# An audio tower on one core: norm and routing stages with a buffer per batch, rows that carry their destination, and three slots for expert weights

## Chip, cores and metric

One NeuronCore of a Trainium2 chip runs the whole program in one launch. The metric is the time of an execution on the device in microseconds (us), as the median of several runs. The profile is one further execution, taken by the hardware profiler. Engines: PE is TensorE (matmul), PEld its weight load, DVE is VectorE, ACT is ScalarE, POOL is GpSimd, SP is SyncE, which here only issues DMAs.

## What is computed

Two layers on 8 sequences of 750 tokens with 128 channels: a token front end, a bidirectional Mamba block, a top-1 mixture of experts, attention with gates, and a top-2 mixture of experts, each with a residual. The parts that matter here, cut:

```python
def _block(x, fw, bw, ln_g, ln_b):            # mamba, end
    out = (f + b) * 0.5
    out = (out - mu) * rsqrt(var + 1e-05) * ln_g + ln_b
    return silu(out) + x
...
def _L0_ffn_ref(x, Wr, br, W1, b1, W2, b2):   # 8 experts, top 1
    routes = argmax(softmax(xt @ Wr + br))
    # each token: y = gelu(xt @ w1 + b1) @ w2 + b2 of its expert
...
def _L1_ffn_ref(x, ln_g, ln_b, w_r, b_r, W1, b1, W2, b2):  # top 2
    topk_vals, topk_idx = top_k(einsum('btd,de->bte', h, w_r) + b_r, 2)
    gates = softmax(topk_vals)
    mixed = sum(expert(topk_idx)(h) * gates)
    return x + mixed
...
h = h + _L0_attn_ref(_layernorm(h), ...)      # mamba
h = h + _L0_ffn_ref(_layernorm(h), ...)
h = h + _L1_attn_ref(_layernorm(h), ...)
h = h + _L1_ffn_ref(_layernorm(h), ...)
```

## The kernel before

Nine stages follow each other, each closed by a barrier of all engines: tok, mamba, n0, f0, n1, attn, n2, f1, sum. At a stage's end POOL resets the stage's semaphores one by one (`Mem.clear`, L71 to L74).

`stage_norm` (L832) is n0, n1 and n2. It goes over 8 batches of 750 tokens, each as 6 tiles of 125 tokens (partitions) by 128 channels. Its work is cut into parts, and `skewed` writes out for each engine a list of (lag, part): in step s the engine does each part for batch s - lag, in the order of the list. So the order of an engine's queue is fixed, and the lags say how far apart in steps two parts of one batch lie. In n0, for DVE before the change: add_both of lag 0 (L1078, the two directions of Mamba), first_stats 1, find_slots 5, last_apply 3 (L161 is the helper that normalises), choose 4, first_apply 1, second_stats 2. POOL: root (L1241, var to the power -0.5) of the first norm with lag 1, bend (L1245 and L1247, gamma and beta) 1, root of the second norm 2, send 5. PE transposes the sum (L958) and the normalised rows (L967) and makes the router's logits (L976) and the prefix sums for positions (L986, L987). ACT copies what PE made and stores the residual.

`choose` (L1127 to L1157) takes the best expert or the best two of each token from the logits, `find_slots` (L1165 to L1176) gives each row its place in the buffer `xs` of its expert, and `send` (L1254) scatters the rows with indirect DMAs from POOL, one for each tile of 125 rows: 6 per batch in n0 and 12 in n2, where each row goes to two experts. A row has 132 columns: 128 channels, and in four more the token, the first choice and the two gates. The rows lie in `xn`, which has 3 slots; so `last_apply` and `find_slots` of batch b wait on `sent` for the rows of batch b - 3 to have landed:

```python
if top:
    dve.wait_ge(sent[b % NX], SENDS * (b // NX))
ln_apply(nc, xn[:, b % NX, :, 0:D], x[:, b % NB], ...).then_inc(xn_ready, 1)
```

n1 has no routing: it adds the experts' output `y` (L1088), normalises, and stores the rows transposed for the attention. Its loads come on SP's queue (L940 h, L944 y).

`stage_moe` (L1272) is f0 (19 tiles) and f1 (31 tiles). A tile is 512 rows of one expert. Its weights are loaded raw and split in two parts, a high half by ACT (L1424) and the remaining low half by POOL (L1526), since a product is made of three passes. Per tile: PE transposes the rows (L1354), four units of `up` (L1365), each with gelu (L1433) and high (L1439) on ACT and low (L1475) on DVE, then `down` (L1377) three units later, take_y (L1445), a transpose back (L1387), `give_y` on DVE (L1503 for top 2 with the gate, L1505 for top 1) which makes `ys`, and on POOL four indirect DMAs (L1539) that send the results to their tokens. `aim` (L1477 to L1495) works out on DVE, from the row's extra columns and the tile's table, the destination `dest` of each row and its gate. POOL's order in tile i is: wait and split both weights of tile i + 2, wait for `ys` of tile i, send it. DVE does `give_y` of tile t - 2 after `low` of the first unit of tile t.

Mamba blanks the buffers `xs` with rows of zeros on ACT's DMA queue.

Of the kernel before, what the change touches and what calls it, by code (L numbers as in the profile page):

```python
# [5 lines left out]
ALU = mybir.AluOpType  # L6
# [13 lines left out]
CAP = 6144  # L20
TS = 512
ROW = 132
# [8 lines left out]
def table_tiles(nc, ctx, top):  # L31

    n = tiles_of(top)
    return [ctx.enter_context(nc.sbuf_tensor(f"table{top}_{k}", [128, w], dt))
            for k, w, dt in (("at", 2 * n, mybir.dt.int32), ("count", n, F32), ("expert", n, F32), ("order", n, F32))]

class Mem:  # L40
# [301 lines left out]
def stage_mamba(nc, a, xln_s, brow_s, mix_s, blank_s):  # L342
# [19 lines left out]
    with ExitStack() as ctx:  # L362
# [25 lines left out]
        blanks = [x.rearrange("(s p a r) c -> s p a (r c)", s=SEQS, p=128, a=4) for x in blank_s]  # L388
# [213 lines left out]
        def _(act):  # L602
            act.wait_ge(w_loaded, 16 * N_W)
            act.wait_ge(zero_made, 1)
# [108 lines left out]
            act.wait_ge(blanked, 16 * 2 * SEQS)  # L713

        @block.gpsimd
        def _(pool):
            make_identity(nc, pool, ident, ident_made)
            nc.gpsimd.memset(zero[:], 0.0).then_inc(zero_made, 1)
            nc.gpsimd.memset(pick_f[:], 0.0).then_inc(pick_made, 1)
# [112 lines left out]
def stage_norm(nc, a, stage, h_in, res_s, keep=None, xT_s=None, xs_s=None, mixed=None, y_in=None, affine=None, top=0, scatter=()):  # L832
# [10 lines left out]
    with ExitStack() as ctx:  # L843
        m = Mem(nc, ctx, stage)
        LN = 1 + (mixed is not None or affine is not None)
        NB, NX = 4, 3
        NTL = tiles_of(top) if top else 0
        p = "f0_" if top == 1 else "f1_"
        ident = m.sb("ident", [128, 128])
# [4 lines left out]
        h = m.sb("h", [T, NB, NT, D])  # L854
        y0 = m.sb("y0", [T, 2, NT, D])
        fb = m.sb("fb", [D, 2, 2, L])
        both = m.sb("both", [D, 2, L])
        xt = m.sb("xt", [T, 2, NT, D])
        g = m.sb("g", [T, NB, NT, D])
        xn = m.sb("xn", [T, NX, NT, ROW])  # L860
        xT = m.sb("xT", [D, 2, L])
        stats = m.sb("stats", [T, NB, 2, NT, 6])
        mv = m.sb("mv", [T, NB, 2, NT, 2])
        var_eps, rstd = m.sb("var_eps", [T, NB, 2, NT]), m.sb("rstd", [T, NB, 2, NT])
# [3 lines left out]
        tok_i, tok = m.sb("tok_i", [T, B, NT], mybir.dt.int32), m.sb("tok", [T, B, NT])  # L868
# [5 lines left out]
        mask = m.sb("mask", [T, 2, NT, E])  # L874
        both_masks = m.sb("both_masks", [T, NT, E])
# [13 lines left out]
        h_loaded = [m.sem(f"h_loaded{s}") for s in range(NB)]  # L889
        y_loaded = [m.sem(f"y_loaded{s}") for s in range(2)]  # L890
        fb_loaded = [m.sem(f"fb_loaded{s}") for s in range(2)]
# [4 lines left out]
        xn_ready, turned_back, xT_ready = m.sem("xn_ready"), m.sem("turned_back"), m.sem("xT_ready")  # L896
# [3 lines left out]
        sent = m.adopt(scatter[0:NX])  # L900
        dve_step = m.sem("dve_step")
        stored = [m.sem(f"stored{s}") for s in range(NB)]
        xT_stored = [m.sem(f"xT_stored{s}") for s in range(2)]
        N_W = (4 if affine is not None else 2 if mixed is not None else 0) + (2 if top == 1 else 0)
        SENDS = 16 * NT * max(top, 1)
# [15 lines left out]
        def _(sp):  # L921
            if mixed is not None:
                sp.dma_start(gamma[:], rows(a["attn_ln_g"], T)).then_inc(w_loaded, 16)
                sp.dma_start(beta[:], rows(a["attn_ln_b"], T)).then_inc(w_loaded, 16)
            if affine is not None:
                sp.dma_start(vec[:, 0:1], col(affine[0])).then_inc(w_loaded, 16)
                sp.dma_start(vec[:, 1:2], col(affine[1])).then_inc(w_loaded, 16)
            if top:
                sp.dma_start(wr[:], a[p + "Wr"]).then_inc(w_loaded, 16)
                sp.dma_start(br[:], rows(a[p + "br"], T)).then_inc(w_loaded, 16)  # L930
            for b in range(B):
                if mixed is not None:
                    if b >= 2:
                        sp.wait_ge(both_ready, b - 1)
                    for d in range(2):
                        sp.dma_start(fb[:, b % 2, d], mixed[2 * b + d]).then_inc(fb_loaded[b % 2], 16)
                if b >= NB:
                    sp.wait_ge(stored[b % NB], 16 * (b // NB))
                    sp.wait_ge(xn_ready, b - NB + 1)
                sp.dma_start(h[:, b % NB], tiles(h_in[b])).then_inc(h_loaded[b % NB], 16)  # L940
                if y_in is not None:
                    if b >= 2:
                        sp.wait_ge(y_added, b - 1)
                    sp.dma_start(y0[:, b % 2], tiles(y_in[b * L:(b + 1) * L])).then_inc(y_loaded[b % 2], 16)  # L944
# [1260 lines left out]
```

## Time and profile before

| | us |
|---|---|
| median of 3 runs | 4557.67 (4557.49 to 4558.57) |
| profiled execution | 4567.2 |
| its span, first to last instruction | 4565.5 |
| stages from the start of the span | tok 0, mamba 192.0, n0 1890.1, f0 2123.4, n1 2369.2, attn 2479.9, n2 3868.2, f1 4151.5, sum 4528.3 |

Over the span PE is busy 71%, DVE 72%, POOL 57%, ACT 51%. A timeline row gives the start in us, the duration in us, engine, line and operation, what it writes and reads, how many there are, and in brackets how long the engine idled before it and what released it. An operation that waits on something is released by the last of what it waited for.

### The profile page before, as it was taken

Reading aid. Unit: us, or ns where it says so; the run is one execution under the profiler, and the core shown is the slowest. Engines: PE = TensorE matmul, PEld = TensorE weight load, DVE = VectorE, ACT = ScalarE, POOL = GpSimd, SP = SyncE. Lnnn points to the kernel's source line nnn. Section 1 sums busy time; section 2 is a strip of 40 time slices with the busy share of each in tenths; the row PEclk is TensorE's granted clock in tenths of the full one; section 3 lists DMA queues with packets and bytes.
Section 4 is the critical chain, followed back from the end, with each engine's and each line's share of the span. In section 5 each row is a group of like instructions: output and inputs, shape, how many; then the busy total and the mean of one; then the engine's idle time right before and its main releaser. Section 6 shows DMA issues by size and latency. Waiting matters only on the chain. (4 is left out here: it accounts for less than half of the span.)

```text
span 4565.5 us, 57766 instructions
## 1 busy us (share of the span) xinstructions
PE 3242.4 (71%) x13088; PEld 2134.9 (47%) x13088; DVE 3281.3 (72%) x7081; ACT 2334.2 (51%) x4447; POOL 2622.0 (57%) x2938
## 2 busy tenths in 40 slices
PE   3388888888888888423742799998998997114663
PEld 2134444443333443223531477777787786113552
DVE  5489899999999999753532587777778786533664
ACT  2155555555554555202630577777778785004673
POOL 1155555555555555454542779778778864354553
PEclk6588899988988999655865799999999999556887
DMA  1133333333333333312213000000000000112224
GB/s 56 63 105 97 106 103 94 93 95 104 107 98 92 106 103 97 98 54 61 89 56 105 4 5 8 12 6 11 8 8 9 8 8 11 51 39 73 89 90 143
DMA packets 210306, 292.54 MB, mean 64 GB/s; under 512 B 30675, under 2 KB 162451, under 8 KB 209972
## 3 DMA queue, kind: packets, MB, share of 16 engines
q1 hardware_dynamic: 141780, 187.49, 14.7%
q10 hardware_dynamic: 50272, 82.63, 4.9%
q0 software_dynamic: 17920, 18.93, 1.5%
q14 instruction: 242, 1.98, 0.1%
q8 instruction: 92, 1.51, 0.1%
HBM read 183.63 MB, written 109.08 MB: 64 GB/s over the span
## 5 line engine op out<-in xcount | busy, mean ns | idle before, releaser
L739 POOL TENSOR_TENSOR mb_dbu<-mb_du,mb_bb 128x375 f32<-128x375 f32 x1024 | 934.1, 915 | 737.5 <-DVE mb_hs L820 635.3
L592 PE MATMUL mb_py<-mb_hc,mb_ident 128*128 128x375 f32 x2048 | 949.4, 568 | 225.6 <-DVE mb_hc L812 115.5
L703 ACT ACTIVATE mb_da<-mb_dt,mb_a_neg 128x375 f32<-128x375 f32 x1024 | 585.6, 575 | 650.4 <-DVE mb_hs L820 632.8
L592 PEld LDWEIGHTS mb_py<-mb_hc,mb_ident 128*128 128x128 f32 x2048 | 377.1, 210 | 539.0 <-DVE mb_hc L812 339.6
L812 DVE TENSOR_TENSOR mb_hc<-mb_hs,mb_cb 128x375 f32<-128x375 f32 x1024 | 534.9, 524 | 50.2 <-PE mb_cb L581 49.7
L2096 POOL TENSOR_TENSOR at_pr<-at_pr,at_gs 125x750 f32<-125x750 f32 x384 | 551.9, 1437 | 30.3
L820 DVE TENSOR_TENSOR_SCAN mb_hs<-mb_da,mb_hs,mb_dbu 128x375 f32<-128x375 f32 x512 | 507.9, 992 | 45.8 <-ACT mb_da L703 45.3
L820 DVE TENSOR_TENSOR_SCAN mb_hs<-mb_da,mb_dbu 128x375 f32<-128x375 f32 x512 | 474.8, 930 | 19.4 <-issue 14.6
L2015 DVE TENSOR_REDUCE at_mx<-at_sc 125x1 f32<-125x750 f32 x384 | 357.9, 932 | 153.2 <-PE at_sc L1801 152.5
L2007 DVE TENSOR_TENSOR at_plo<-at_pt,at_phi 125x375 fp32r<-125x375 f32 x768 | 384.1, 541 | 71.1 <-ACT at_phi L1902 65.2
L1813 PE MATMUL at_pt<-at_ident,at_pr 125*125 125x125 f32 x2304 | 354.8, 289 | 28.4 <-DVE at_plo L2007 14.2
L1902 ACT ACTIVATE at_phi<-at_pt 125x375 fp32r<-125x375 f32 x768 | 337.0, 485 | 41.8 <-PE at_pt L1813 32.5
L1813 PEld LDWEIGHTS at_pt<-at_ident,at_pr 125*125 125x125 f32 x2304 | 302.6, 188 | 117.1 <-DVE at_plo L2007 53.3
L1912 ACT ACTIVATE at_pr<-at_sc,at_nm 125x750 f32<-125x750 f32 x384 | 342.7, 892 | 4.7 <-DVE at_nm L2019 4.1
L1365 PE MATMUL f_up<-f_xh,f_w 128*128 128x512 f32 x600 | 219.5, 483 | 166.1 <-POOL f_w L1526 156.9
L1539 POOL DMA_INDIRECT y<-f_ys,f_dest x200 | 207.8, 1039 | 224.2 <-DVE f_ys L1503 109.5
L1475 DVE TENSOR_TENSOR f_lo<-f_raw,f_hi 128x512 fp32r<-128x512 f32 x200 | 166.7, 837 | 208.6 <-ACT f_hi L1439 207.5
L967 PE MATMUL n_pb<-n_ident,n_xn 125*128 125x125 f32 x144 | 36.2, 423 | 380.5 <-DVE n_xn L161 378.6
L1801 PE MATMUL at_sc<-at_khh,at_q 128*125 128x376 f32 x768 | 297.6, 387 | 9.2 <-issue 7.1
L1824 PE MATMUL at_po<-at_phi,at_v 125*128 125x376 f32 x768 | 270.4, 352 | 0.5 <-ACTq L1949 0.5
L1801 PE MATMUL at_sc<-at_kll,at_q 128*125 128x376 f32 x768 | 258.4, 336 | 0.0
L1824 PE MATMUL at_po<-at_plo,at_v 125*128 125x376 f32 x768 | 258.4, 336 | 0.0
(255 smaller groups left out, 6373.9 us busy)
## 6 DMA issues: line engine op xcount, KB each, us to landing
mb_bb<-brow SPq DMA_DIRECT2D x128, 750.0 KB, 5.2
xs<-mb_zero ACTq DMA_DIRECT2D x32, 1584.0 KB, 5.8
f_wraw<-in_f_W SPq DMA_DIRECT2D x50, 512.0 KB, 3.3
f_xr<-xs SPq DMA_DIRECT2D x50, 264.0 KB, 3.2
n_h<-h SPq DMA_DIRECT2D x24, 375.0 KB
h<-n_h ACTq DMA_DIRECT2D x24, 375.0 KB
mb_xs<-xln SPq DMA_DIRECT2D x16, 375.0 KB, 5.6
mix<-mb_ost ACTq DMA_DIRECT2D x32, 187.5 KB, 1.9
```

The source lines that it names most:

```text
L592: nc.tensor.matmul(py[:, c, 0:H], ident[:], hc[:, j % 4], start=(n == 0), stop=(n == D_STATE - 1)).then_inc(summed, 1)
L703: nc.scalar.activation(da[:, j % 2, 0:H], dt[:, d, c, k * H:(k + 1) * H], ACT.Exp, scale=a_neg[:, d, c, n:n + 1]).then_inc(da_ready, 1)
L739: nc.gpsimd.tensor_tensor(dbu[:, j % 4], du[:, d, c, k * H:(k + 1) * H], bb[:, g % 4, n % BN], ALU.mult).then_inc(dbu_ready, 1)
L812: nc.vector.tensor_tensor(hc[:, j % 4], hs[:, n, c], cb[:, j // 2 % 2, k:k + H], ALU.mult).then_inc(hc_ready, 1)
L820: nc.vector.tensor_tensor_scan(hs[:, n, c], da[:, j % 2, 0:H], dbu[:, j % 4], 0.0 if k == 0 else hs[:, n, c, H - 1:H], ALU.mult, ALU.add). ...
L1801: last = nc.tensor.matmul(sc[u % 2][0:T, g, 0:W], q2[:, hd % 2, k * T:(k + 1) * T], kk[:, hd % 2, g * (L - W):g * (L - W) + W], start=(p = ...
L1813: last = nc.tensor.transpose(pt[0:T, g, jk * T:(jk + 1) * T], pr[:, u % 3, (3 * g + jk) * T:(3 * g + jk + 1) * T], ident[0:T, 0:T])
L1824: last = nc.tensor.matmul(po[:, 0:W], v[:, vp, jk, hd], part[:, gi % 2, jk], start=(jk == 0 and p == 0), stop=(jk == NT - 1 and p == 1))
L1912: nc.scalar.activation(split(pr[:, u % 3]), src, ACT.Exp, bias=nm[:, u % 4:u % 4 + 1], scale=SCALE, accum_out=rs[:, u % 4:u % 4 + 1]).then ...
L2007: nc.vector.tensor_tensor(plo[dst], pt[0:T, g, 0:3 * T].rearrange("p (k t) -> p k t", k=3), phi[dst], ALU.subtract).then_inc(lo_ready, 1)
L2015: nc.vector.tensor_reduce(mx[:, c:c + 1], src, mybir.AxisListType.XY, ALU.max).then_inc(maxed, 1)
L2096: nc.gpsimd.tensor_tensor(pr[:, u % 3], pr[:, u % 3], gs[:, c:c + 1].to_broadcast([T, L]), ALU.mult).then_inc(scaled, 1)
```

## The change

1. `Mem.clear` clears each run of consecutive semaphore numbers with one instruction.
2. `stage_norm`: `h`, `xn`, `slot` and the first and second statistics have a buffer per batch, and `fb`, `y0` and `xt` three. The waits on `sent`, on the residual's store and on `turned_back` for a free slot are gone; `sent` is waited for at the stage's end alone. The lags are new: each part lies one step behind the part that feeds it, and the lists are in another order. In n0 `last_apply` has lag 4, choose 5, find_slots 6, send 7. In n2 these are 3, 4, 5, 6, in n1 the last is 2. The weights' loads move from SP's queue to ACT's. In n2 ACT copies the rows for the second choice.
3. Rows have 130 columns: 128 channels, destination, gate. A row for the second choice is a row of its own with its own destination. Blank rows carry the mark `SKIP` as their destination (one more memset and two more stores in mamba). `aim` is gone from the mixture of experts; `give_y` copies the destination and multiplies by the gate column. The tables that the norm stage hands over shrink to expert and first row.
4. `stage_moe`: three slots for weights, four for rows and biases, three for `ys`. ACT splits the weights of tiles 0 and 1 ahead of everything, and from then on, in units 0 and 2 of tile t, the two of tile t + 1; SP's order is rows, weights, bias.

```diff
@@ Mem.clear
-        for s in self.sems:
-            self.nc.gpsimd.sem_clear(s)
+        nums = sorted(s.num for s in self.sems)
+        at = 0
+        for i in range(len(nums)):
+            if i + 1 == len(nums) or nums[i + 1] != nums[i] + 1:
+                self.nc.gpsimd.sem_clear(range(nums[at], nums[i] + 1))
+                at = i + 1
@@ stage_norm
-        NB, NX = 4, 3
+        APPLY = 2
+        SECOND = 3 if mixed is not None else 2
+        LAST = SECOND + 1 if LN == 2 else 2
-        xn = m.sb("xn", [T, NX, NT, ROW])
+        xn = m.sb("xn", [T, B, R, NT, ROW])
...
             def last_apply(b):
-                if b >= NX:
-                    dve.wait_ge(turned_back, b - NX + 1)
-                    if top:
-                        dve.wait_ge(sent[b % NX], SENDS * (b // NX))
...
+            if top:
+                parts.append((LAST + 2, find_slots))
+            parts.append((LAST, last_apply))
+            if top:
+                parts.append((LAST + 1, choose))
+            if LN == 2:
+                parts += [(APPLY, first_apply), (SECOND, second_stats)]
             if mixed is not None:
                 parts.append((0, add_both))
             parts.append((1, first_stats))
-            if top:
-                parts.append((5, find_slots))
-            parts.append((3, last_apply))
-            if top:
-                parts.append((4, choose))
-            parts.append((1, first_apply))
-            if LN == 2:
-                parts.append((2, second_stats))
...
+            parts = []
+            if top:
+                parts.append((LAST + 3, send))
             if mixed is not None:
-                parts.append((1, bend))
+                parts.append((APPLY, bend))
             if LN == 2:
-                parts.append((2, lambda b: root(b, 1)))
-            if top:
-                parts.append((5, send))
+                parts.append((SECOND, lambda b: root(b, 1)))
+            parts.append((1, lambda b: root(b, 0)))
@@ stage_moe, ACT
-            split_w(0, 0)
-            split_w(0, 1)
+            for i in range(2):
+                split_w(i, 0)
+                split_w(i, 1)
             take_x(0)
...
+                if u % J == 0 and 0 < u // J and u // J + 1 < NTL:
+                    split_w(u // J + 1, 0)
                 if u % J == 1 and u // J + 1 < NTL:
                     take_x(u // J + 1)
-                if u % J == 2 and u // J + 1 < NTL:
-                    split_w(u // J + 1, 0)
-                if u % J == 3 and u // J + 1 < NTL:
+                if u % J == 2 and 0 < u // J and u // J + 1 < NTL:
                     split_w(u // J + 1, 1)
@@ stage_moe, DVE
             def give_y(i):
+                dve.wait_ge(x_loaded[i % 4], 16 * (i // 4) + 16)
...
+                nc.vector.tensor_copy(dest[:, i % 3].unsqueeze(2), xr[:, i % 4, :, D:D + 1])
                 dve.wait_ge(y_turned, i + 1)
@@ stage_moe, POOL
-            split_w(0, 0)
-            split_w(0, 1)
-            split_w(1, 0)
-            split_w(1, 1)
+            for i in range(3):
+                split_w(i, 0)
+                split_w(i, 1)
             for i in range(NTL):
-                if i + 2 < NTL:
-                    split_w(i + 2, 0)
-                    split_w(i + 2, 1)
                 pool.wait_ge(ys_ready, i + 1)
...
+                if i + 3 < NTL:
+                    split_w(i + 3, 0)
+                    split_w(i + 3, 1)
```

## Rows read from the trace of the kernel before

**Rows 1.** Windows by stage (n0, f0, n1, n2, f1): length, engines' busy us, PEclk, DMA share, GB/s.

```profile
1890.10:2123.40 233.30, 52.60 (x224) 47.98 (x224) 119.05 (x606) 20.31 (x25) 117.58 (x88) 0.50 0.26 67
2123.40:2369.20 245.80, 164.03 (x608) 126.05 (x608) 114.27 (x153) 139.36 (x229) 129.52 (x117) 0.78 0.25 75
2369.20:2479.90 110.70, 12.02 (x48) 8.97 (x48) 35.56 (x169) 6.37 (x8) 11.42 (x10) 0.50 0.38 111
3868.20:4151.50 283.30, 39.47 (x176) 37.23 (x176) 111.43 (x670) 9.46 (x16) 137.56 (x121) 0.50 0.17 45
4151.50:4528.30 376.80, 247.56 (x992) 190.37 (x992) 221.13 (x435) 248.52 (x404) 205.98 (x189) 0.83 0.28 83
```

**Rows 2.** By line, L73: the clears of the program, then those ending n0.

```profile
L73 POOLq EVENT_SEMAPHORE_RANGE_CLEAR  x284: 37/38/47, 190.4 to 4565.2; - x142
...
L73 POOLq EVENT_SEMAPHORE_RANGE_CLEAR  x45: 37/38/47, 2119.9 to 2123.1; - x45
```

**Rows 3.** Timeline of n0: first send, one last_apply, last send.

```profile
1970.30 1.44 POOL L1254 DMA_INDIRECT xs<-n_xn,n_slot  x1 [0.25 <-issue]
...
2008.72 1.63 DVE L161 TENSOR_SCALAR n_xn<-n_h,n_mv,n_rstd 125x128 f32<-125x128 f32 x6 [9.00 <-DMA xs<-n_xn,n_slot]
...
2114.37 1.19 POOL L1254 DMA_INDIRECT xs<-n_xn,n_slot  x1 [0.30 <-issue]
```

**Rows 4.** By line, L1254, n0 and n2: ns minimum, median, maximum; who waited.

```profile
L1254 POOL DMA_INDIRECT xs<-n_xn,n_slot x144: 1185/1187/1444, 1970.3 to 4142.3; - x144
...
  DVE n_xn L161: 142.4, 10
```

**Rows 5.** Waits of n0: us in total, times, longest.

```profile
DVE n_lg L1127 <- PE n_lgp L976: 28.4, 8, 3.9
```

**Rows 6.** Groups of n0 by line and shape, POOL: busy us, mean ns, idle before.

```profile
L1241 POOL TENSOR_TENSOR n_rstd<-n_var_eps,n_mhalf 125x6 f32<-125x6 f32 x16 | 24.6, 1537 | 31.0 <-DVE n_var_eps L155 30.2
...
L1245 POOL TENSOR_TENSOR n_g<-n_g,n_gamma 125x768 f32<-125x768 f32 x8 | 18.9, 2366 | 55.3 <-DVE n_g L161 55.3
L1247 POOL TENSOR_TENSOR n_g<-n_g,n_beta 125x768 f32<-125x768 f32 x8 | 15.0, 1871 | 0.6
```

**Rows 7.** Timeline of n2: first send, one last_apply, last send.

```profile
3933.90 1.30 POOL L1254 DMA_INDIRECT xs<-n_xn,n_slot  x1 [0.22 <-issue]
...
3953.89 1.63 DVE L161 TENSOR_SCALAR n_xn<-n_g,n_mv,n_rstd 125x128 f32<-125x128 f32 x6 [17.70 <-DMA xs<-n_xn,n_slot]
...
4142.29 1.20 POOL L1254 DMA_INDIRECT xs<-n_xn,n_slot  x1 [0.30 <-issue]
```

**Rows 8.** Waits of n1.

```profile
DVE n_h L1088 <- DMA n_y<-y: 57.1, 8, 10.3
```

**Rows 9.** Timeline of f1: from one weight split to the next sends.

```profile
4386.58 3.22 DVE L1485 TENSOR_TENSOR f_gate<-f_second,f_xr 128x4 f32<-128x4 f32 x1
...
4387.25 2.52 POOL L1526 TENSOR_TENSOR f_w<-f_wraw,f_w 128x512 fp32r<-128x512 f32 x2
...
4388.58 0.96 PE L1365 MATMUL f_up<-f_xh,f_w 128*128 128x512 f32 x3 [3.28 <-POOL f_w L1526]
...
4390.19 0.15 DVE L1494 TENSOR_TENSOR f_dest<-f_late,f_who 128x4 uint32<-128x4 f32 x1
...
4391.63 0.69 DVE L1503 TENSOR_TENSOR f_ys<-f_yp,f_gate 128x512 f32<-128x512 f32 x1
...
4393.09 1.29 POOL L1539 DMA_INDIRECT y<-f_ys,f_dest  x1 [3.32 <-DVE f_ys L1503]
```

**Rows 10.** Waits of f1: up for the weights' low half.

```profile
PE f_up L1365 <- POOL f_w L1526: 103.5, 30, 4.3
```

**Rows 11.** By line, L1539: the sends of f0 and f1.

```profile
L1539 POOL DMA_INDIRECT y<-f_ys,f_dest x200: 969/973/1492, 2156.6 to 4522.5; - x100
```

**Rows 12.** Timeline of n0: a last_apply beside sends (DVE, then POOL).

```profile
2086.05 1.79 DVE L161 TENSOR_SCALAR n_xn<-n_h,n_mv,n_rstd 125x128 f32<-125x128 f32 x6 [11.03 <-DMA xs<-n_xn,n_slot]
...
2087.26 1.20 POOL L1254 DMA_INDIRECT xs<-n_xn,n_slot  x1 [0.30 <-issue]
```

More of the change, by code:

```diff
@@ L28, in tiles_of, with table_tile @@
     return (B * L * top + E * (TS - 1)) // TS
[L31 to L35, printed above, removed]
+def table_tile(nc, ctx, top):
+    return ctx.enter_context(nc.sbuf_tensor(f"table{top}", [128, 2 * tiles_of(top)], mybir.dt.int32))
 class Mem:
@@ L387, in stage_mamba @@
         zero = m.sb("zero", [128, 6 * ROW])
-        blanks = [x.rearrange("(s p a r) c -> s p a (r c)", s=SEQS, p=128, a=4) for x in blank_s]
+        blanks = [x[0:E * CAP].rearrange("(s p a r) c -> s p a (r c)", s=SEQS, p=128, a=4) for x in blank_s]
+        rest = [x[E * CAP:E * CAP + TS].rearrange("(p r) c -> p (r c)", p=128) for x in blank_s]
         zero_made, blanked = m.sem("zero_made"), m.sem("blanked")
@@ L603, in _ @@
             act.wait_ge(w_loaded, 16 * N_W)
-            act.wait_ge(zero_made, 1)
+            act.wait_ge(zero_made, 2)
+            for x in rest:
+                act.dma_start(x, zero[:, 0:TS // 128 * ROW]).then_inc(blanked, 16)
             nc.scalar.activation(a_neg[:], a_neg[:], ACT.Exp).then_inc(a_step, 1)
@@ L899, in stage_norm @@
         rows_ready = m.sem("rows_ready")
-        sent = m.adopt(scatter[0:NX])
         dve_step = m.sem("dve_step")
-        stored = [m.sem(f"stored{s}") for s in range(NB)]
+        stored = m.sem("stored")
         xT_stored = [m.sem(f"xT_stored{s}") for s in range(2)]
+        sent = m.adopt(scatter[0:1])[0] if top else None
         N_W = (4 if affine is not None else 2 if mixed is not None else 0) + (2 if top == 1 else 0)
-        SENDS = 16 * NT * max(top, 1)
         def tiles(ap):
@@ L1037, in gap @@
                 nc.scalar.activation(gate[:, 1], gate[:, 0], ACT.Exp).then_inc(exp_ready, 1)
-            parts = []
+            parts = [(LAST, read_back)]
+            if top == 2:
+                parts += [(LAST + 1, gap), (LAST, copy_rows)]
             if mixed is not None:
-                parts += [(0, halve), (2, silu)]
-            parts += [(3, keep_h), (3, read_back)]
-            if top == 2:
-                parts.append((4, gap))
+                parts += [(0, halve), (APPLY, silu)]
+            parts.append((LAST, keep_h))
             skewed(parts)
-            for s in range(NB):
-                act.wait_ge(stored[s], 16 * len(range(s, B, NB)))
+            act.wait_ge(stored, 16 * B)
             if xT_s is not None:
@@ L1204, in _ @@
                 step(nc.vector.tensor_tensor_scan(ends[:], one8[:], nt_f[:], 0.0, ALU.mult, ALU.add))
-                step(nc.vector.tensor_tensor(cmp[:, 0:NTL], jota[:].unsqueeze(2).to_broadcast(wt), ends[:].unsqueeze(1).to_broadcast(wt), ALU.is_ge))
-                step(nc.vector.tensor_reduce(tile_e[:], cmp[:, 0:NTL], AX_X, ALU.add))
-                step(nc.vector.tensor_tensor(pick[:, 0:NTL], cmp[:, 0:NTL], nt_f[:].unsqueeze(1).to_broadcast(wt), ALU.mult))
-                step(nc.vector.tensor_reduce(first[:, 0:NTL], pick[:, 0:NTL], AX_X, ALU.add))
@@ L1219, in _ @@
-                step(nc.vector.tensor_copy(tab[:, NTL:2 * NTL], row0[:, 0:NTL]))
+                step(nc.vector.tensor_tensor(cmp[:], jota[:].unsqueeze(2).to_broadcast(wt), ends[:].unsqueeze(1).to_broadcast(wt), ALU.is_ge))
+                step(nc.vector.tensor_reduce(tile_e[:], cmp[:], AX_X, ALU.add))
+                step(nc.vector.tensor_tensor(pick[:], cmp[:], nt_f[:].unsqueeze(1).to_broadcast(wt), ALU.mult))
+                step(nc.vector.tensor_reduce(first[:], pick[:], AX_X, ALU.add))
@@ new lines, in _ @@
+                step(nc.vector.tensor_tensor(local[:], jota[:], first[:], ALU.subtract))
+                step(nc.vector.tensor_scalar(local[:], local[:], float(TS), None, ALU.mult))
+                step(nc.vector.scalar_tensor_tensor(row0[:], tile_e[:], float(CAP), local[:], ALU.mult, ALU.add))
+                step(nc.vector.tensor_scalar(tab[:, NTL:2 * NTL], row0[:], float(E * CAP), None, ALU.min))
+                step(nc.vector.tensor_scalar(tab[:, 0:NTL], tile_e[:], float(E - 1), None, ALU.min))
@@ L1464, in _ @@
         def _(dve):
-            step = chain(dve, dve_step, 0)
-            dve.wait_ge(nth_made, 1)
-            step(nc.vector.tensor_copy(nth[:], nth_i[:]))
             def split_x(i):
@@ L1512, in _ @@
                     split_x(u // J + 1)
-                if u % J == 2 and u < NU:
-                    aim(u // J)
                 if (u - LAG - 1) % J == 0 and 0 <= (u - LAG - 1) // J - 1 < NTL:
@@ L2171, in build @@
     xT = scratch("xT", B, D, L)
-    xs = [scratch(f"xs{i}", E * CAP, ROW) for i in range(2)]
+    xs = [scratch(f"xs{i}", E * CAP + TS, ROW) for i in range(2)]
     y = [scratch(f"y{i}", (i + 1) * B * L, D) for i in range(2)]
```

352 lines of the change are left out of this document (155 added, 197 removed).

## The prediction

> **What bounds the kernel now.** I first cut the span at the stage barriers and read the busy time of each engine per stage [rows 1]. In none of the five stages that the change touches is an engine busy all the time: n0 lasts 233.3 us with DVE and POOL at about 118 each, n2 283.3 us with DVE at 111 and POOL at 138, f1 376.8 us with PE and ACT at 248. So each is a chain of waits between engines, and the question for each stage is which wait closes the chain, and whether the change opens it.
>
> **The end of a stage.** 284 single clears run on POOL in the whole program, 45 of them at the end of n0 from 2119.9 to 2123.1 [rows 2], about 0.065 to 0.07 us each from start to start, while all engines wait at the barrier. Sum 284 x 0.065 = 18.4 us, all of it on the path.
>
> **n0 and n2.** The 48 sends of n0 go out between 1970.30 and 2115.56 [rows 3], which is 145.3 us. A send lasts 1.187 and the next starts 0.30 later, so 48 of them are 48 x 1.49 = 71.5 us of POOL's time. The rest of the interval is POOL waiting for DVE, and DVE waiting for POOL's sends: last_apply of batch b writes the buffer from which batch b-3 was sent, and sits 9.00 us at 2008.72 for the landing of those rows [rows 3]. Ten such waits take 142.4 us in n0 and n2 [rows 4]. They make a ring: apply, turn, logits, choose, find, send, landing, apply, once per three batches but with all parts of a step in one queue order, so nothing overlaps the sends. Inside the ring also lies the wait of choose for the logits, 28.4 us for 8 batches [rows 5].
>
> **The change, n0.** A buffer per batch takes the wait for `sent` away altogether; what is late next? The candidates are POOL's own queue and DVE's. POOL per batch: six sends 8.95, the two bends 2.37 + 1.87 = 4.24, two roots 2 x 1.36 = 2.72 (median; mean 1.54) [rows 4, 6]: 15.9 us. DVE per batch: 119.05 / 8 = 14.9 [rows 1], plus what is left of the logits wait: logits now starts beside find_slots and last_apply (some 3 us of DVE's work), so of 3.55 (28.4 / 8) I keep 1.4. That is 16.3. So both engines need about 16 us per step, against 145.3 / 8 = 18.2 per batch between first and last send, after a fill of 80.2 us (1890.1 to 1970.3).
> Fill: the first send moves from the sixth step to the eighth, but a step holds no wait within itself. I add up the parts that exist in each step: 0 to 2 hold the add, the first statistics and at the end one first_apply and go at the pace of the loads, 23 us for the three; 3 and 4 add the second statistics and last_apply, 10 and 11 us (POOL's bend lies between first_apply and them); 5 and 6 are DVE's full step, 16 and 17. My estimate of the ends: 7, 17, 23, 33, 44, 60, 77. So the first send is at 78 us, about where it is now (bounds 70 and 95). From there POOL is the bound, and what it still has to do is 8 x 8.95 = 71.6 of sends, bends of batches 5 to 7, 3 x 4.24 = 12.7, and six roots, 8.2: it ends at 170.5. Behind the last send now lie 2123.4 - 2115.6 = 7.8 us, of which 2.9 are clears (counted above); 4.9 stay. n0: 170.5 + 4.9 = 175.4 against 233.3 - 2.9 = 230.4, a gain of 55; I take **-53**, as each bend can hold one DVE operation up for about 1.5 us. Bounds -25 (both queues at 18 to 19 us a step and a fill of 95) and -62.
>
> **The change, n2.** 96 sends from 3933.90 to 4143.49, 209.6 us for 96 x 1.49 = 143 of sends; DVE waits 17.70 at 3953.89 [rows 7]. Here POOL needs 12 x 1.49 + 2.72 = 20.6 per batch and DVE 111.43 / 8 = 13.9 + 1.4 [rows 1], so POOL alone is the bound. The first send comes after six steps of 4 to 14 us, at 53 us (bounds 48 and 68; now 65.7). 53 + 143.1 + seven roots 9.5 = 206, with 5.1 behind it 211, against 283.3 - 2.9 = 280.4: 69. I take **-67**; bounds -50 and -75. The copy of the rows for the second choice is new on ACT; ACT is busy 9.46 us in the whole stage [rows 1], the copy of 750 columns is like the read back of 0.8 to 1.0 us, and send comes three steps later: 0. The weights that move to ACT's queue and the smaller memset shorten the start, 0 to -2, in the fill above.
>
> **n1.** Each add waits for the load of y, 57.1 us for 8 batches [rows 8], and the stage moves 111 GB/s. SP no longer waits for the stores, but the same bytes go through; the last three applies and stores stay behind the last add. I take **-6**, bounds -14 and +2.
>
> **MoE.** The change speaks of weights split two tiles ahead, so I looked for what `up` waits for: 103.5 us in f1 for the low half of the weights, made on POOL [rows 10]. But the rows of one tile show a ring [rows 9]: split pair 4387.25 to 4389.77, `up` of the next tile 4388.58, gelu, high, low, `ys` 4391.63, POOL idle 3.32 until it has that `ys`, four sends from 4393.09 at 0.973 + 0.30 each [rows 11], and then the next split, at about 4393.09 + 4 x 1.273 + 0.3 = 4398.5, 11.3 us after the last. In the diff POOL's order is splits of tiles 0, 1, 2, sends of 0, splits of 3, sends of 1, splits of 4: exactly that of before. The split for tile t+1 still stands behind the sends of t-2, and those behind `ys` of t-2, which DVE makes after low of the first unit of tile t. The third weight slot and ACT's earlier halves do not touch this ring, as ACT's halves were already ready for POOL (the pair in rows 9 runs without a wait). The removed `aim` is off the ring: its operation at 4386.58 sits 3.22 beside the split pair and ends at 4389.80 [rows 9], and `low` and `ys` of the ring come after gelu and high, which follow the `up` of 4388.58. The copy of the destination that `give_y` gets does lie before `ys`: no row shows it; the nearest is the last operation of `aim`, which writes the same four columns in 0.15 us [rows 9], and as it may run in DVE's idle time or wait on POOL a little, 0 to 0.25 per tile, I take 0.08 x 50 = +4. The start of each stage I take at -2.5 (POOL finds the second tile's high halves ready, a pair being 2.52), -5 for both. Sum **-1**, bounds -8 and +12.
>
> **mamba**: one more memset and two more stores of blanks at its start, while the weights land: 0, bounds -1 and +2. The clears: three ranges or so remain per stage, 27 x 0.065 = 1.8, so **-16.6**, bounds -10 and -17.5.
>
> **Sum**: -16.6 - 53 - 67 - 6 - 1 + 0 = -143.6 on the profiled 4567.2: 4423.6. The profiled run lies 9.5 above the median of 4557.67, so the forecast for the median is **4414**. The share of POOL's draining at stage ends can move it by 5 either way.
>
> **A rule that speaks against it.** Sends and DVE's work now lie side by side, where before DVE mostly waited for the sends. The row: a last_apply at 2086.05 that ran beside sends took 1.79 instead of 1.63, and the send at 2087.26 took 1.20 as any other [rows 12]; the slowest of 144 took 1.444 [rows 4]. The Trainium skill, "SBUF — State Buffer", section "SBUF: two separate sides", says that DVE in a two-port mode and GpSimd lock each other out of a shared port pair, and that a GpSimd DMA's descriptors are then written late, 620 ns becoming about 3100. By that rule each send beside DVE would be up to 2.5 us longer, an estimate from that page, and if all 144 were, the time would be near 4414 + 357 = 4771; the trace here agrees only in the other direction, DVE being the one held.
>
> **Rivals.**
> (a) *The deeper pipeline fills slowly and DVE becomes the bound*: each step has more operations in one order, and POOL's bends hold DVE. n0 then gains 25 and n2 50, the lower bounds above: 4414 + 28 + 17 = **4459**. For it: DVE and POOL are both at 16 us in n0, with no slack. Against: in n2 POOL is alone.
> (b) *The MoE ring does open, as the words of the change say.* Then a tile costs what its busiest engine needs, 248 / 31 = 8.0 in f1 and PE's 164 / 19 = 8.6 in f0 [rows 1], against 11.3: 31 x 3.2 + 19 x 2.5 = 147 less, **4270**. Against it: the order of POOL's queue is unchanged.
> (c) *Sends become dearer beside DVE's work*: all 144 sends lie on the path after the change, so from 142 / 144 = 0.99 us more per send, a pitch of 2.48, the change is slower. That DVE operations beside POOL's arithmetic are held 3.22 us [rows 9] shows that a shared resource exists. At a pitch of 3.0: 144 x 1.51 = 217, **4631**. Against: 1.444 is the longest send seen.
>
> **How the numbers follow.** Forecast 0.72 (4384 to 4440, from the bounds of n0 and n2 above, the smaller terms and the draining), (a) 0.18 (4440 to 4475), (b) 0.05, (c) 0.03, the change doing nothing because another wait of the same length takes the place of the one for `sent` 0.02. The range takes the forecast's own and somewhat over half of (a): **4382 to 4460**. The measurement tells about 0.2% (9 us) from no change: faster 0.95, within 0.02, slower 0.03.
>
> **What would show it.** No `L161` waiting for a DMA of `xs`; in n0 sends from about 78 us after the start, with POOL busy without a gap after it, 176 us in all; n2 211 us with twelve sends back to back per batch; three clears per stage; `up` still waiting for POOL's low half about 3 us in each tile, period 11.3. It is wrong if n0 stays above 200 us, if the sends' mean is above 1.4 us, or if the tile period of f1 falls under 10.5.

## Result and profile after

The changed kernel takes 4441.87 us (median of 4 runs, 4422.1 to 4447.78) against 4558.12 for the kernel before, a ratio of 0.9733 (95% interval 0.97 to 0.9766). The forecast was 4414 with a range of 4382 to 4460: the sign is as forecast and the time lies inside the range; of the gain of 144 us that was forecast, 28 are missing. The profiled execution took 4438.1 us (span 4436.4).

The windows by stage of the changed kernel (n0, f0, n1, n2, f1; columns as in [rows 1]):

```profile
1883.80:2064.10 180.30, 51.10 (x224) 46.58 (x224) 120.09 (x601) 19.87 (x25) 117.76 (x87) 0.51 0.32 87
2064.10:2304.90 240.80, 157.97 (x608) 122.09 (x608) 106.95 (x133) 138.79 (x229) 130.25 (x116) 0.80 0.23 76
2304.90:2413.50 108.60, 12.08 (x48) 8.97 (x48) 36.26 (x169) 6.37 (x8) 11.11 (x10) 0.50 0.38 113
3801.20:4019.80 218.60, 40.62 (x176) 36.60 (x176) 109.49 (x665) 14.56 (x24) 137.72 (x119) 0.50 0.23 58
4019.80:4399.40 379.60, 256.90 (x992) 199.11 (x992) 181.58 (x217) 247.85 (x404) 209.36 (x188) 0.81 0.25 82
```

POOL's busy time in n0 and n2 is what it was in [rows 1] (117.6 and 137.6): no work went away there, only the idle time between. In f1 DVE lost 40 us of busy time with `aim`, and the stage did not get shorter.

| stage | before | after | gain | forecast of the gain, clears included |
|---|---|---|---|---|
| n0 | 233.3 | 180.3 | 53.0 | 56 |
| n2 | 283.3 | 218.6 | 64.7 | 70 |
| f0 and f1 | 622.6 | 620.4 | 2.2 | 4 |
| n1 | 110.7 | 108.6 | 2.1 | 8.5 |
| the rest | 3315.5 | 3308.5 | 7.0 | 5.5 |

By line, the clears (count, ns minimum, median, maximum) and the sends of the norm stages of the changed kernel, to be set beside [rows 2, 4]:

```profile
L72 POOLq EVENT_SEMAPHORE_RANGE_CLEAR  x18: 43/100/283, 189.6 to 4436.0; - x18
...
L1244 POOL DMA_INDIRECT xs<-n_xn,n_slot x144: 1185/1187/1982, 1963.5 to 4013.8; - x144
```

284 clears became 18. The sends have the same median beside DVE's work; a few are longer. No line "DVE n_xn waits for DMA xs" is left among the waits of n0; what is left of the logits wait (28.4 us in [rows 5]) is:

```profile
DVE n_lg L1132 <- PE n_lgp L972: 3.8, 2, 3.1
```

POOL's timeline in n0 (first send, then the place of one pause, last send):

```profile
1963.48 1.43 POOL L1244 DMA_INDIRECT xs<-n_xn,n_slot  x1 [0.24 <-issue]
...
1971.20 1.98 POOL L1244 DMA_INDIRECT xs<-n_xn,n_slot  x1 [0.30 <-issue]
1973.21 1.81 POOL L1233 TENSOR_TENSOR n_g<-n_g,n_gamma 125x768 f32<-125x768 f32 x1
1975.10 2.47 POOL L1235 TENSOR_TENSOR n_g<-n_g,n_beta 125x768 f32<-125x768 f32 x1
1977.54 2.66 POOL L1229 TENSOR_TENSOR n_rstd<-n_var_eps,n_mhalf 125x6 f32<-125x6 f32 x2
1980.42 1.29 POOL L1244 DMA_INDIRECT xs<-n_xn,n_slot  x1 [0.23 <-issue]
...
2042.61 1.19 POOL L1244 DMA_INDIRECT xs<-n_xn,n_slot  x1 [0.30 <-issue]
2046.89 1.20 POOL L1244 DMA_INDIRECT xs<-n_xn,n_slot  x1 [3.09 <-issue]
...
2058.86 1.19 POOL L1244 DMA_INDIRECT xs<-n_xn,n_slot  x1 [0.30 <-issue]
```

The first send comes 79.7 us after the stage's start (forecast 78), and from then on POOL goes from sends to bends to roots to sends without a wait on another engine: its own queue is the bound. One thing in it is new: 3.09 us of standstill at 2043.8, "issue", that is with nothing in the profile that it waits for. n2 has two of these:

```profile
3854.41 1.30 POOL L1244 DMA_INDIRECT xs<-n_xn,n_slot  x1 [0.22 <-issue]
...
3926.04 1.19 POOL L1244 DMA_INDIRECT xs<-n_xn,n_slot  x1 [5.10 <-issue]
...
3988.42 1.19 POOL L1244 DMA_INDIRECT xs<-n_xn,n_slot  x1 [2.95 <-issue]
...
4013.80 1.19 POOL L1244 DMA_INDIRECT xs<-n_xn,n_slot  x1 [0.30 <-issue]
```

Here the first send comes at 53.2 us (forecast 53), the last ends at 4014.99, 160.6 us later (forecast 153 from its start); the two pauses are 8.05 less two ordinary gaps of 0.30, 7.4 of the 7.6 that are missing.

In f1 the waits say what they said before ([rows 10]: 103.5):

```profile
PE f_up L1351 <- POOL f_w L1487: 91.8, 28, 5.0
...
POOL y L1495 <- DVE f_ys L1468: 111.9, 29, 4.1
```

The period of a tile, from POOL's split pairs of tile 3 to 30, is (4371.6 - 4060.5) / 27 = 11.5 us; before it was (4500.7 - 4193.1) / 27 = 11.4.

### The profile page after: what moved, and what is told of

Read it like the earlier page. It is cut to its first block and busy times, and to the rows that moved or that the text cites. A ratio compares the mean times of both kernels' runs of the same rounds, so it can differ in the third digit from the quotient of the medians.

```text
span 4436.4 us, 57084 instructions
## 1 busy us (share of the span) xinstructions
PE 3239.1 (73%) x13088; PEld 2134.9 (48%) x13088; DVE 3233.8 (73%) x6833; ACT 2337.3 (53%) x4455; POOL 2626.2 (59%) x2935
## 5 line engine op out<-in xcount | busy, mean ns | idle before, releaser
L1457 DVE TENSOR_TENSOR f_lo<-f_raw,f_hi 128x512 fp32r<-128x512 f32 x200 | 220.3, 1101 | 255.8 <-ACT f_hi L1423 254.6
L582 PEld LDWEIGHTS mb_cb<-mb_bc,mb_pick 64*128 64x128 f32 x512 | 99.3, 196 | 302.1 <-issue 168.0
```

## Experiments

### The clears alone

```diff
-        for s in self.sems:
-            self.nc.gpsimd.sem_clear(s)
+        nums = sorted(s.num for s in self.sems)
+        ...
+                self.nc.gpsimd.sem_clear(range(nums[at], nums[i] + 1))
```

> The kernel before with the grouped clears alone. Theory of the prediction: 284 clears become 18, 266 x 0.065 = 17 us off the path, so a ratio to the kernel before of 0.9963 (4541 us), each stage shorter by its own number of clears x 0.065 (n0, n2: 2.7). Rival: a clear of a range costs by its length, then nothing is gained (ratio 1.000). Second rival: the time goes into the wait of POOL at the stage's end instead, gain under 8 us.

Ratio 0.9975 (0.9964 to 0.9987), 11 us with an interval of 6 to 16. 17 range clears of 45 to 262 ns (median 109) stand in place of 284, and n0 is 230.5, n2 280.8 in the windows by stage:

```profile
1885.70:2116.20 230.50, 52.58 (x224) 47.97 (x224) 119.01 (x606) 20.32 (x25) 117.61 (x88) 0.50 0.26 68
3853.80:4134.60 280.80, 39.49 (x176) 37.25 (x176) 111.32 (x670) 9.47 (x16) 137.62 (x120) 0.50 0.17 45
```

These are 2.8 and 2.5 less than in [rows 1], as 45 x 0.065 = 2.9 says. A range does cost by its length: 138 ns for the 20 semaphores of tok, 216 for the 33 of mamba, some 6 ns each. But a single clear takes 65 ns from start to start [rows 2], so the rival by which nothing is gained falls. The total is below the 17 us expected, which lie just outside the interval; the second rival, a gain under 8 us, lies inside it and is argued against by the windows alone.

### Buffers without the new lags, lags without the new buffers

The changed kernel with the lags and list orders of before:

```diff
-        APPLY = 2
-        SECOND = 3 if mixed is not None else 2
-        LAST = SECOND + 1 if LN == 2 else 2
+        APPLY, SECOND, LAST = 1, 2, 3
...
+            if mixed is not None:
+                parts.append((0, add_both))
+            parts.append((1, first_stats))
+            if top:
+                parts.append((5, find_slots))
+            parts.append((3, last_apply))
...
+            parts = [(1, lambda b: root(b, 0))]
```

> The changed kernel with the lags and the list orders of before in the norm stages (first apply 1, second 2, last 3, choose 4, find and send 5, the queues' lists as they were), so only the buffers are new there. Theory A, the wait for the landed rows was all and the new lags only fill: n0 180 and n2 219 us, total as the changed kernel, 4442. Theory B, both are needed: without the wait the chain of one step remains, root on POOL, first apply on DVE, bend or second statistics, second root, sends. In n2 that is 1.4 + 2.6 + 2 + 1.4 + 17.9 = 25 us per batch in place of 20.6, n2 about 250 to 260; in n0 some 20 us per batch, n0 195 to 210; total about 4500. Theory C, the lags are all: total near 4540.

And the changed kernel with the wait of before in `last_apply`:

```diff
+                if top and b >= 3:
+                    dve.wait_ge(sent[b % 3], 16 * NT * top * (b // 3))
                 ln_apply(nc, xn[:, b, 0, :, 0:D], x, mv[:, b, r], rstd[:, b, r]).then_inc(xn_ready, 1)
```

> The changed kernel, but the last apply of batch b waits again for the landed rows of batch b - 3 (three semaphores as before); lags and orders are the new ones. With the new lags the rows of b - 3 are sent in the same step in which b is applied, so a step becomes sends + landing + last apply + choose + first apply + bend + root in a row. Theory A and B: n0 about 26 us per batch from batch 3 on, n0 225 to 235, n2 about 27 to 30 us per batch, 255 to 275; total 4530 to 4550. Theory C (the lags are all): n0 and n2 stay within 10 us of the changed kernel, total below 4460.

Ratios 0.9788 (0.977 to 0.9806) and 0.9893 (0.9874 to 0.9913). The windows of n0 and n2, first with the buffers alone:

```profile
1887.00:2077.30 190.30, 52.60 (x224) 47.98 (x224) 116.53 (x601) 20.32 (x25) 117.62 (x87) 0.50 0.30 82
3814.40:4056.80 242.40, 39.45 (x176) 37.22 (x176) 110.35 (x665) 15.33 (x24) 137.71 (x119) 0.50 0.21 52
```

then with the lags alone, and their wait in n2:

```profile
1881.60:2095.50 213.90, 52.30 (x224) 47.79 (x224) 116.35 (x601) 19.88 (x25) 117.56 (x87) 0.50 0.26 73
3828.30:4089.20 260.90, 40.60 (x176) 36.58 (x176) 107.42 (x665) 14.55 (x24) 137.36 (x119) 0.50 0.19 48
...
DVE n_xn L161 <- DMA xs<-n_xn,n_slot: 98.4, 5, 19.7
```

Against the clears alone (230.5 and 280.8) the buffers bring 40.2 in n0 and 38.4 in n2, the lags 16.6 and 19.9, and both together 50.2 and 62.2. (Both kernels also have the rest of the change, and the one with the lags alone counts its sends on three semaphores, which the section after next shows to be worth 3.4 and 5.3.) Theory B stands in kind: both are needed for the whole gain, and the buffers bring more. Its sizes were too large: it had n0 at 195 to 210, n2 at 250 to 260 and some 4500 in all, and 190.3, 242.4 and 4469.92 came. With the old lags POOL's second root waits for DVE in the three steps of n2 that have sends and both roots:

```profile
3922.43 1.36 POOL L1229 TENSOR_TENSOR n_rstd<-n_var_eps,n_mhalf 125x6 f32<-125x6 f32 x1
3928.51 1.33 POOL L1229 TENSOR_TENSOR n_rstd<-n_var_eps,n_mhalf 125x6 f32<-125x6 f32 x1 [4.71 <-DVE n_var_eps L155]
3930.05 1.26 POOL L1244 DMA_INDIRECT xs<-n_xn,n_slot  x1 [0.22 <-issue]
```

4.71 us between the two roots, and the next step's first root is 3947.77 - 3922.43 = 25.3 us later, the number that theory B gave for a step; but the later steps of n2 have fewer roots or none. With the lags alone I had expected a step of 26 to 30 us and n0 at 225 to 235, n2 at 255 to 275: n2 came out within that, n0 11 lower than the lower end. The wait for the landing came back (98.4 us in five waits in n2); that n0 escaped because the in-step chains of before did not is my reading, and was not tried.

### Half of the sends

```diff
                 for r in range(top):
-                    for k in range(NT):
+                    for k in range(NT // 2):
                         nc.gpsimd.indirect_dma_start(
...
-                pool.wait_ge(sent, 16 * B * NT * top)
+                pool.wait_ge(sent, 16 * B * (NT // 2) * top)
```

> The changed kernel with only the first 3 of 6 tiles of rows of each batch sent (24 sends in n0, 48 in n2, half of them left out, so half of the tokens get no expert; their result rows are filled in mamba by 24 more stores, so that no row is unwritten). If POOL's sends set n0 and n2 from the first send on, half of them takes away 24 x 1.49 = 36 us in n0 and 48 x 1.49 = 72 us in n2 until DVE's step of 16 (n0) and 14 to 15 us (n2) takes over: n0 from 180 to 150 to 160, n2 from 219 to 155 to 170. Rival, DVE is already the bound: n0 and n2 move by less than 10 us.

```profile
1938.80:2094.50 155.70, 50.91 (x224) 46.45 (x224) 116.55 (x601) 19.88 (x25) 88.95 (x63) 0.51 0.32 91
3832.60:3982.90 150.30, 40.61 (x176) 36.60 (x176) 110.23 (x665) 14.55 (x24) 80.22 (x71) 0.50 0.25 63
```

The windows of n0 and n2: 24.6 and 68.3 us less, n2 with 150.3 under the 155 to 170 expected. The sends are the bound of n2 nearly one for one (72 us were taken out), and of n0 in part (36 were), where DVE's step of about 16 us lies right under POOL's. So rival (a) had the second bound right, and not the first. (This kernel leaves half of the rows out of the experts and ran once. Mamba is 55 us longer in it, with the 24 stores, so its total is not compared.)

### Three semaphores instead of one

```diff
-        sent = m.adopt(scatter[0:1])[0] if top else None
+        sent = m.adopt(scatter[0:3]) if top else None
...
-                            oob_is_err=False).then_inc(sent, 16)
+                            oob_is_err=False).then_inc(sent[b % 3], 16)
```

> The changed kernel, but the sends of the norm stages count on three semaphores in turn, as before, instead of one; nothing waits on them before the stage's end. In the profiled run of the changed kernel POOL stands still for 3.09 us ahead of the 40th send of n0 and for 5.10 and 2.95 us ahead of the 40th and 79th of n2, and where the three semaphores were kept (the kernel with the new lags and the old wait) it does not. Theory: the room behind one semaphore is used up after 39 sends; then n0 is 177.6 and n2 211, 11 us less in all (ratio to before about 0.971). Rival: the pause comes from sends following each other without a wait; then all three pauses stay and the time too.

The windows of n0 and n2, and POOL's longest wait ahead of a send in n2 (last column):

```profile
1880.60:2057.50 176.90, 52.31 (x224) 47.80 (x224) 118.46 (x601) 19.87 (x25) 116.28 (x87) 0.50 0.32 89
3791.00:4004.30 213.30, 40.60 (x176) 36.60 (x176) 110.18 (x665) 14.55 (x24) 138.80 (x119) 0.50 0.24 59
...
POOL xs L1244 <- issue: 28.8, 96, 0.3
```

In the changed kernel that last line reads 36.3, 96, 5.1. All three pauses are gone, and n0 and n2 are at 176.9 and 213.3, where the prediction had 176 and 211. Ratio to before 0.9697 (0.9681 to 0.9714), so 16 us below the changed kernel's, with intervals that overlap: that the pauses hang on the one semaphore rests on the traces. These agree over six kernels: n0 and n2 take 178.5 to 180.3 and 218.6 to 219.9 us in the three with all buffers, all lags and one semaphore (this section's base and the first and third runs of the next section), and 176.9 to 177.5 and 212.2 to 213.3 in the three with three semaphores. The rival, that sends without a wait between them are enough, falls.

### Where the ring of an expert tile lies

In the changed kernel, the transpose back and `give_y` of tile t - 2 go ahead of the first `up` unit and of its `low`:

```diff
+                if (u - LAG - 1) % J == 0 and 0 <= (u - LAG - 1) // J - 1 < NTL:
+                    turn_y((u - LAG - 1) // J - 1)
                 if u < NU:
                     up_layer(u)
...
-                if (u - LAG - 1) % J == 0 and 0 <= (u - LAG - 1) // J - 1 < NTL:
-                    turn_y((u - LAG - 1) // J - 1)
```

(the same on DVE with `low` and `give_y`).

> The changed kernel; in the expert stages the transpose back and give_y of tile t - 2 come ahead of the first up unit of tile t in PE's and DVE's queues instead of behind it. Theory of the prediction: the ring of a tile is up, gelu, high, low, ys, sends, split, up; this edit takes up to ys out of it, so POOL needs 2.5 + 5.1 = 7.7 us per tile and the next bound is ACT or PE with 8.0 to 8.6. Tile period from 11.5 to about 9, f1 from 380 to about 300, f0 from 241 to about 200, total about 4320. Rival: the period is held by a second chain (ACT's order, or DVE held beside POOL's split), then it stays above 10.8 and the total above 4405.

Ratio 0.9574 (0.9556 to 0.9592), f0 213.4 and f1 343.2, period 10.3: the ring of the prediction was the bound, and it is open. It did not fall to 9, as another closed. The timeline of f1 of this kernel:

```profile
4240.37 2.52 POOL L1487 TENSOR_TENSOR f_w<-f_wraw,f_w 128x512 fp32r<-128x512 f32 x2
4240.41 0.67 ACT L1429 ACTIVATE f_yT<-f_y,f_bias 128x512 f32<-128x512 f32 x1
4240.54 2.91 DVE L1457 TENSOR_TENSOR f_lo<-f_raw,f_hi 128x512 fp32r<-128x512 f32 x1 [1.06 <-ACT f_hi L1423]
...
4241.14 1.11 PE L1373 MATMUL f_yp<-f_ident,f_yT 128*128 128x128 f32 x4 [2.88 <-ACT f_yT L1429]
...
4243.44 0.68 DVE L1468 TENSOR_TENSOR f_ys<-f_yp,f_xr 128x512 f32<-128x512 f32 x1
...
4244.89 0.99 POOL L1495 DMA_INDIRECT y<-f_ys,f_dest  x1 [2.00 <-DVE f_ys L1468]
```

PE, and with it `up`, waits 2.88 us for the `y` that ACT takes late, and `low`, 0.69 us when alone, lasts 2.91 beside POOL's split pair and ends when it ends. `ys` comes only then.

The same edit on the kernel before, with two weight slots and `aim`:

> The kernel before (two weight slots, aim, 132 columns) with only the transpose back and give_y of tile t - 2 ahead of up and low in PE's and DVE's queues, as in the run on the changed kernel that took f0 from 240.8 to 213.4 and f1 from 379.6 to 343.2. If the third slot and the earlier splits have no part in the ring, the same edit gives the same here: f0 245.8 to about 218, f1 376.8 to about 341, total 64 us less, ratio 0.986. Rival: with two slots the loads of the weights or ACT's late halves hold the tile, then f0 and f1 fall by less than half of that.

Ratio 0.9903 (0.9886 to 0.9921), f0 222.6 and f1 354.2, period 10.6: 45.8 us less than before in both stages, where the changed kernel gained 63.8 with the same edit. That is between theory (64) and rival (under half of it). So the new slots, the earlier splits and the missing `aim` are worth nothing that the stages show as long as the ring is closed. Once it is open the two kernels differ by 576.8 - 556.6 = 20.2 us, of which 58 clears at 0.065 are 3.8; some 16 are left to the three. Which of them it is was not tried.

Then `take_y`, `turn_y` and `give_y` a whole unit earlier:

```diff
+                if (u - LAG) % J == 0 and 0 <= (u - LAG) // J - 1 < NTL:
+                    take_y((u - LAG) // J - 1)
                 if u < NU:
                     gelu(u)
```

> The changed kernel with take_y, the transpose back and give_y one unit earlier on ACT, PE and DVE (unit 3 of tile t - 1, behind that unit's own work on PE and DVE, ahead of its gelu on ACT). The last run showed the new ring of the variant: PE waits 2.9 us for the y that ACT takes only after unit 3, and low sits beside POOL's split for 2.9 to 4.0 us. One unit more of slack (about 2 us) with no wait of up on it: period from 10.2 to 9 or less, limited by ACT's 8.0 and PE's 8 per tile; f1 about 305, f0 about 190, total near 4310. Rival: DVE's low, held beside POOL's split pair in every tile, is the bound; then the period stays above 10 and f1 above 335.

Ratio 0.9546 (0.953 to 0.9562), f1 327.0, f0 214.5 (nothing gained there over the first edit), period 9.8, so between theory and rival. The timeline of f1:

```profile
4173.06 2.53 POOL L1487 TENSOR_TENSOR f_w<-f_wraw,f_w 128x512 fp32r<-128x512 f32 x2
...
4173.82 2.33 DVE L1457 TENSOR_TENSOR f_lo<-f_raw,f_hi 128x512 fp32r<-128x512 f32 x1 [1.64 <-ACT f_hi L1423]
...
4176.15 0.68 DVE L1468 TENSOR_TENSOR f_ys<-f_yp,f_xr 128x512 f32<-128x512 f32 x1
...
4177.60 0.99 POOL L1495 DMA_INDIRECT y<-f_ys,f_dest  x1 [2.01 <-DVE f_ys L1468]
```

`up` no longer waits for `y`, but `ys` still stands behind the `low` that POOL's own split holds: split, `ys`, sends, split is now the ring.

### The version that combines them

> The changed kernel with the two edits that helped: three semaphores for the norm stages' sends, and y a unit earlier in the expert stages. If they are independent: 4442 - 11 (n0 177, n2 212) - 78 (f0 214, f1 327) = 4352 on the profiled run's footing, ratio to before 0.952. Rival: shorter norm stages do nothing to the others, but the pauses return elsewhere; then the ratio stays at 0.9546.

> As both_mended, and give_y stands ahead of low of unit 3 on DVE. In the run before, low of that unit was held to the end of POOL's split pair (2.32 us), ys came behind it, and POOL idled 2.0 us until the sends: a ring of split 2.5, ys 0.8, handover 0.8, four sends 5.2 and gaps, 9.8 us. Theory: with ys ahead of that low, ys is made during the pair, POOL goes without a wait and the period falls to ACT's 8.0 or POOL's 8.0 plus handovers, 8.3 to 9.0; f1 about 290, f0 about 190, ratio about 0.938. Rival: ys is itself held beside the split pair (or waits for the transpose), then the period stays at 9.8 and the ratio at 0.952.

The second differs from the first by the place of `give_y` on DVE alone:

```diff
+                if (u - LAG) % J == 0 and 0 <= (u - LAG) // J - 1 < NTL:
+                    give_y((u - LAG) // J - 1)
                 if u < NU:
                     low(u)
```

Three semaphores and y a unit earlier give 0.9539 (0.9516 to 0.9563): 177.1, 212.2, 213.0 and 327.6 us in n0, n2, f0 and f1, each stage as in the single experiment, though the total shows no more than a part of the 11 us against 0.9546. With `ys` ahead of `low` it is 0.9471 (0.9452 to 0.949), 4322.02 us, the fastest of all; f0 and f1 there:

```profile
2069.90:2270.60 200.70, 147.81 (x608) 113.31 (x608) 106.72 (x133) 137.15 (x229) 134.89 (x116) 0.83 0.29 91
3979.50:4292.90 313.40, 233.83 (x992) 180.01 (x992) 186.21 (x217) 246.63 (x404) 216.06 (x188) 0.88 0.31 99
...
POOL y L1496 <- DVE f_ys L1469: 35.8, 18, 3.5
```

POOL's wait for `ys` in f1 falls from 62.9 us (28 waits) in the first version to 35.8 (18), the mean period to 9.3. The expectation's ratio of 0.938 and f1 of 290 were not reached: the period is 7.8 to 8.4 in some tiles and 9.7 to 10.8 in others. The trace shows what stands in the others; this is one such tile:

```profile
4146.36 3.40 DVE L1458 TENSOR_TENSOR f_lo<-f_raw,f_hi 128x512 fp32r<-128x512 f32 x1 [0.55 <-ACT f_hi L1424]
4146.68 2.53 POOL L1488 TENSOR_TENSOR f_w<-f_wraw,f_w 128x512 fp32r<-128x512 f32 x2
4149.76 0.68 DVE L1469 TENSOR_TENSOR f_ys<-f_yp,f_xr 128x512 f32<-128x512 f32 x1
4151.22 1.28 POOL L1496 DMA_INDIRECT y<-f_ys,f_dest  x1 [2.02 <-DVE f_ys L1469]
```

Here the `low` of the unit before, which still stands ahead of `ys`, is the one that lasts to the end of POOL's pair. In 13 of the 18 waits the `low` just ahead of `ys` is held like this (1.8 to 3.6 us), and in 4 the copy of the destination is (1.25 us beside a split, 0.16 to 0.20 otherwise). Where neither is, POOL idles 0.17 us ahead of its sends, but for the last two tiles.

## Why the prediction was right, and where not

**Clears.** Right in kind. 16.6 us were forecast, the single experiment gives 11 (6 to 16). Two ranges per stage are left, 18 in all, where three and 27 were forecast.

**n0 and n2, mechanism.** Right: the wait for landed rows goes, POOL's queue is late next, from a first send at 79.7 and 53.2 us (78 and 53 forecast). That is not luck: DVE's first seven steps in n0 end at 10, 17, 25, 36, 46, 62 and 78 us, where 7, 17, 23, 33, 44, 60 and 77 were estimated. Taking half of the sends out confirms the bound in n2 and, with DVE just under it, in n0. What the text called filling, the new lags, is more than that: they bring 17 and 20 us by themselves, and without them 10 and 24 us of the gain are lost.

**n0 and n2, size.** The term that failed is "8 x 8.95" and "8 x 17.9" of sends without a gap: the pauses of 3.09, 5.10 and 2.95 us lie in it, 10.2 us over the ordinary gaps. The diff showed that `sent` became one semaphore; the rows of before, with three, had no such pause, and I priced the edit at nothing without a word. Without the pauses the stages take 176.9 and 213.3, and the forecast's terms give 230.4 - 53 = 177.4 and 280.4 - 67 = 213.4.

**The rule against it.** The sends beside DVE's work rose in n0 from a mean of 1.202 to 1.250 us and in n2 from 1.195 to 1.199, the longest is 1.982: 48 x 0.05 = 2.3 us in n0. So rival (c) falls by a factor of some twenty. The Trainium skill, "SBUF — State Buffer", section "Who interferes with whom", says that a DVE instruction with two inputs in SBUF contends with a GpSimd instruction that reads SBUF, and that whoever starts first blocks the other. The expert stages agree with the first: in the changed kernel 34 of the 200 executions of `low`, which has two such inputs, last 2.9 to 3.6 us, and each ends 0.56 us after a split pair of POOL; the others take 0.69. On the second the trace does not decide: 13 of the 34 start up to 0.52 us ahead of the pair and are held all the same, while at their start a send was running on POOL. So it is beside POOL's arithmetic, far more than beside its sends, that DVE is held in this kernel. In n0 the bends hold it too: the small operation at L155 (variance plus epsilon) lasts 1.05 to 1.70 us in 6 of its 16 executions, beside a bend, and 0.17 in the others, near the 1.5 us per bend that the prediction allowed for. That a shared port does it is the page's account, which no run here sets apart from another cause.

**MoE.** Right: POOL's order is unchanged, so the third slot opens nothing; period 11.4 before, 11.5 after. The edit that does open it, y ahead of `up`, takes 27 and 36 us. What the prediction had as a rival price for the open ring, ACT's 8.0 us per tile, is not reached as a mean, as the ring of split, held `low`, `ys` and sends follows at 9.8, and at 9.3 in the last version. The copy of the destination was put at +4 and the start at -5; f1 came out 2.8 longer and f0 5.0 shorter in the profile, but the same code gave 376.2 to 379.6 for f1 in the profiles of other runs, so these two small terms can't be told apart. The copy lasts 0.16 us in each of the 50 tiles. With the clears alone f0 is 241.8 and f1 375.2: the gain of the two stages is no more than that of their 58 clears.

**n1.** Here a term failed: -6 was forecast beyond the clears, and nothing of it came. The stage is 2.1 us shorter, 42 clears at its end are 42 x 0.065 = 2.7, and the kernel with the clears alone has the same n1:

```profile
2358.00:2466.50 108.50, 12.02 (x48) 8.98 (x48) 35.53 (x169) 6.37 (x8) 11.44 (x10) 0.50 0.38 113
```

SP indeed waits less, 12.6 us in 2 waits between its loads where it was 38.8 in 10. But the issue of a load of 375 KB then holds SP for up to 7.8 us, where in the kernel before it was 5.9 at most and 4.0 at the start of the stage. The last issue ends 79.3 us after the stage's start (before: 77.1), and the adds still wait for y:

```profile
DVE n_h L1097 <- DMA n_y<-y: 47.8, 8, 10.2
...
2324.41 4.11 SPq L936 DMA_DIRECT2D n_h<-h  x1
2328.57 7.80 SPq L940 DMA_DIRECT2D n_y<-y  x1
```

The wait was moved from the semaphore into the queue; the stage's rate of 113 GB/s is nearly that of before, 111.

**The footing.** The last step took 9.5 us off, because the profiled run of before lies that much above its median. That was the scatter of one run, not a property: the kernel before gave medians of 4558 to 4564 in the later comparisons, and the changed kernel's profiled run lies 3.8 under its median. On the profiled runs alone the sum was 4423.6, against 4438.1: 14.5 us. By the table n0 and n2 are 8.3 short, and the three semaphores give 8.7 back in them; n1 is 6.4 short and the expert stages 1.8, and the rest gained 1.5 more than forecast. The other 13.3 of the 28 are the 9.5 and the 3.8.

**Rival (a)**, DVE as the bound with n0 at -25 and n2 at -50, falls by the first sends' times and by POOL's timeline without waits. **Rival (b)** is not what the change did, but what it left to be done: the combined version gets 120 us below the changed kernel (4322 against 4442), some 9 of them in n0 and n2. (Its price of 147 was summed with 3.2 and 2.5 us a tile; by its own 11.3 - 8.0 and 11.3 - 8.6 it is 154.)

## What to carry to other kernels

Before trusting that a deeper buffer breaks a ring, write out each queue's order before and after side by side; where the order is the same, as POOL's here, the ring is the same, and moving one small step (`ys` ahead of `up`, then ahead of `low`) does what the third weight slot did not. A buffer per batch and lags that put each part a step behind its producer belong together: either alone left 10 to 42 us per stage on the table here. Read what a change does to the semaphores of its DMAs as well as to its waits.

## What the runs showed of the hardware beyond expectation

With one semaphore for the norm stages' sends POOL stood still ahead of the 40th send of n0 and ahead of the 40th and 79th of n2, for 2.9 to 5.2 us, in each of the four kernels so built that send all rows; with half of the sends it stood still ahead of the 40th of n2 and not in n0, which has 24. With three semaphores, so 36 sends on one at most (three batches of 12 in n2), no such pause was seen in n0 or n2. What fills up after 39 sends was not tried.

In the changed kernel each `low` that lasts long ends 0.56 us after a split pair of POOL, whether it started up to 0.52 us ahead of the pair or 0.19 us into it; in the last version some start 1.8 us into it and end there too.
